# First layer of a two-layer graph network: y kept as three 16-bit parts, split on GpSimd, and summed with six 16-bit products a column instead of two 32-bit ones

## What was changed

Each value of y is kept as three bf16 parts whose sum is y: ScalarE copies the PSUM tile once in 32 bits and once in bf16 (the first part); GpSimd then subtracts the first part, copies the rest to bf16 (the second) and subtracts again (the third), three operations of 128x512 per pair of tiles, 25 pairs, each waiting for the one before. The store of a pair waits for the third. Rows of `y_d` grow from 1024 to 1536 bytes. The column one-hots are bf16, and each of the two products of a column becomes three, one per part, summed in PSUM. The operation on `jumps` keeps its place on GpSimd but comes behind the split of the eighth pair; the tiles ahead of the sort's transpose shrink to 0 to 36, and the transpose of `goes_row` comes at tile 33. The last ScalarE copies of the sort wait for the last store of y, whose parts share their place. The diff, without the lists of semaphore names:

```diff
--- before.py
+++ after.py
@@ -79,7 +79,9 @@
     OH = COLS // 2
     MASKED = 9
     EARLY = 6
-    GOES_AT, Q_AT = 35, 40
+    GOES_AT, Q_AT = 33, 36
+    JUMPS_AT = 8
+    YW = 3 * D // 2
     assert WW <= P and COLS <= KR and OH <= 512 and E <= P * KR and NP_ * 512 < 2 ** 24
     assert WW * HC < HIGH and HIGH * HIGH <= 2 ** 24 and KR < HIGH and NPAIR <= 16
     assert OH % 4 == 0 and OH <= 512 and NT - 1 - Q_AT <= NBT // 2 and 2 * NBT * PP <= P
@@ -89,7 +91,7 @@
 
     edge_rows_d = dram("edge_rows_d", [KP, 4 * P], F32)
     step_tile_d = dram("step_tile_d", [KP], I32)
-    y_d = dram("y_d", [NP_, D], F32)
+    y_d = dram("y_d", [NP_, YW], F32)
     ha_d = dram("ha_d", [NP_ - P, R * AW], F32)
     x1_d = dram("x1_d", [NP_, D], F32)
     kl_d = dram("kl_d", [KP * H, KW], F32)
@@ -107,7 +109,7 @@
             return ctx.enter_context(nc.semaphore(name))
 
         nodes = sb("nodes", [P, NT * AW], F32)
-        RW = 25600
+        RW = 25888
         region = sb("region", [P, RW], F32)
         ZW = 4864 + NT * RH
         edge_z = sb("edge_z", [P, ZW], F32)
@@ -198,6 +200,9 @@
         w_f = view(region, 10 * KR, KR)
         masks = [view(region, GA + KR // 2 * t, KR // 2).bitcast(BF16) for t in range(NPAIR)]
         cells_i = view(region, RW - COLS, COLS).bitcast(I32)
+        y_words = [view(local_t, 0, 2, YW), view(region, RW - COLS, 2, YW)]
+        y_parts = [w.bitcast(BF16).rearrange("p t (k n) -> p t k n", k=3) for w in y_words]
+        assert 2 * YW <= COLS and 2 * YW <= KP
         assert GA + NPAIR * KR // 2 <= RW - COLS
         win = [view16(region, GA, TB, WW)] + [view16(region, GA + TB * WW // 2 * n, TB // 2, WW, 2) for n in range(1, 4)]
         at = [view16(region, GA + 2 * TB * WW + TB * HC * n, 2, TB // 2, HC, 2) for n in range(3)]
@@ -258,9 +263,11 @@
         x_two = [view(region, o + 2 * D * h, 2, D) for h in range(2)]; o += 4 * D
         h_out = view(region, o, R, AW); o += R * AW
         h_rows = [h_out] + [view(region, o + R * AW * n, R, AW) for n in range(2)]
-        assert 2 * R * AW <= 4 * D * RING
-        rows0 = [view(region, o + 4 * D * n, 4, D) for n in range(RING)]; o += 4 * D * RING
-        sel0 = [view(region, o + 4 * SPAN * n, 4, SPAN) for n in range(SEL)]; o += 4 * SPAN * SEL
+        assert 2 * R * AW <= 4 * YW * RING
+        rows0 = [view(region, o + 4 * YW * n, 4, YW) for n in range(RING)]; o += 4 * YW * RING
+        parts0 = [w.bitcast(BF16).rearrange("p u (k n) -> p u k n", k=3) for w in rows0]
+        sel0 = [view(region, o + 2 * SPAN * n, 2 * SPAN).bitcast(BF16).rearrange("p (u n) -> p u n", u=4) for n in range(SEL)]
+        o += 2 * SPAN * SEL
         assert o <= RW
         o = 2 * COLS
         xts = [view(edge_z, o + 2 * DC * P * h, 2, DC, P) for h in range(2)]; o += 4 * DC * P
@@ -336,7 +343,7 @@
             scaled exps w_turned w_ready aparts sel_made acc_zero msgs segs added den_made rden_made res_made sum_made
             x2_ps fin_made""".split()
         (pads_set, edges_in, acol_in, w_in, iotas, setup, sort_ps, sort_in, y_ps, y_done, y_kept, bt_made, masked,
-         counted, v_made, goes_made, cells_made, scans, summed, wp_made, split_made, grids_made, at_made, at_filled, win_v, win_a, moved,
+         counted, v_made, goes_made, y_split, scans, summed, wp_made, split_made, grids_made, at_made, at_filled, win_v, win_a, moved,
          halves_made, s_near, s_made, o_ps, y_ready, segs0, sel0_near, sel0_made, added0, pool_turns, rows_stored,
          firsts_made, step_rows, steps_stored, tables_ps, tables_out, local_out, lasts_io, near_kept, firsts_io,
          kl_kept, links_io, links_made, wT_in, relu_made, stats_made, stats_seen, aggr_made, veps_made, rstd_made,
@@ -1124,9 +1131,9 @@
                         sp.dma_start(w_last[n], W[R - 2 + n].rearrange("(c p) f -> p c f", p=P)).then_inc(w_in, 16)
                 if it + 2 < ITN:
                     load_chunk(it + 2)
-                sp.wait_ge(y_kept, 2 * it + 2)
+                sp.wait_ge(y_split, 3 * it + 3)
                 sp.dma_start(y_d[2 * it * P:2 * it * P + 2 * P, :].rearrange("(t p) n -> p t n", p=P),
-                             y_two[it % 2]).then_inc(y_stored[it % 2], 16)
+                             y_words[it % 2]).then_inc(y_stored[it % 2], 16)
 
 
             sp.wait_ge(pads_set, 6)
@@ -1312,8 +1319,21 @@
                                          bass.IndirectOffsetOnAxis(ap=i_i[:, b:b + 1], axis=0),
                                          bounds_check=KP - 1, oob_is_err=True).then_inc(step_rows, 16)
 
-            g.wait_ge(goes_made, 1)
-            g.tensor_tensor(jumps, jumps, wd[:, 1, :].unsqueeze(1).to_broadcast([P, WW, BK]), ALU.mult).then_inc(goes_made, 1)
+            def split(it):
+                y, parts = y_two[it % 2], y_parts[it % 2]
+                g.wait_ge(y_kept, 4 * it + 4)
+                g.tensor_tensor(y, y, parts[:, :, 0, :], ALU.subtract).then_inc(y_split, 1)
+                g.wait_ge(y_split, 3 * it + 1)
+                g.tensor_copy(parts[:, :, 1, :], y).then_inc(y_split, 1)
+                g.wait_ge(y_split, 3 * it + 2)
+                g.tensor_tensor(parts[:, :, 2, :], y, parts[:, :, 1, :], ALU.subtract).then_inc(y_split, 1)
+
+            for it in range(ITN):
+                if it == JUMPS_AT:
+                    g.wait_ge(goes_made, 1)
+                    g.tensor_tensor(jumps, jumps, wd[:, 1, :].unsqueeze(1).to_broadcast([P, WW, BK]),
+                                    ALU.mult).then_inc(goes_made, 1)
+                split(it)
 
             for h in range(2):
                 g.wait_ge(y_stored[h], 16 * ((ITN + 1 - h) // 2))
@@ -1380,8 +1400,10 @@
                 par, h = tile // 2 % 2, tile % 2
                 a.wait_ge(y_ps, tile + 1)
                 if tile >= 4 and h == 0:
+                    a.wait_ge(y_split, 3 * (tile // 2) - 3)
                     a.wait_ge(y_stored[par], 16 * ((tile // 2 - 2) // 2 + 1))
                 a.copy(y_two[par][:, h, :], ps[:, tile % 2, 0:D]).then_inc(y_kept, 1)
+                a.copy(y_parts[par][:, h, 0, :], ps[:, tile % 2, 0:D]).then_inc(y_kept, 1)
                 a.copy(sums0[:, tile * D:(tile + 1) * D], ps[:, tile % 2, D:2 * D]).then_inc(y_done, 1)
 
             near_turns = [0]
@@ -1448,6 +1470,7 @@
                     a.copy(bucket_row[0:1, 512:KR], ps[0:1, 7, 0:KR - 512]).then_inc(sort_in, 1)
 
             a.wait_ge(o_ps, NBT)
+            a.wait_ge(y_stored[1], 16 * (ITN // 2))
             for h in range(2):
                 a.activation(cells_i[:, h * OH:(h + 1) * OH], ps[:, 4 + h, 0:OH], ACT.Copy, scale=128.0).then_inc(sort_in, 1)
 
@@ -1692,8 +1715,9 @@
                     if c:
                         t.wait_ge(added0, 4 * (c - 1) + u + 1)
                     for h in range(2):
-                        mm = t.matmul(ps[:, u, h * D:(h + 1) * D], lhsT=sel0[c % SEL][:, u, h * P:(h + 1) * P],
-                                      rhs=rows0[c % RING][:, u, :], start=True, stop=True)
+                        for k in range(3):
+                            mm = t.matmul(ps[:, u, h * D:(h + 1) * D], lhsT=sel0[c % SEL][:, u, h * P:(h + 1) * P],
+                                          rhs=parts0[c % RING][:, u, k, :], start=(k == 0), stop=(k == 2))
                     mm.then_inc(segs0, 1)
 
             def small_weights():
```

More of the change, by code:

```diff
@@ L329, in graph_layers @@
         names = """pads_set edges_in acol_in w_in iotas setup sort_ps sort_in y_ps y_done y_kept bt_made masked counted v_made
-            goes_made cells_made scans summed wp_made split_made grids_made at_made at_filled win_v win_a moved halves_made s_near s_made
+            goes_made y_split scans summed wp_made split_made grids_made at_made at_filled win_v win_a moved halves_made s_near s_made
             o_ps y_ready segs0 sel0_near sel0_made added0 pool_turns rows_stored firsts_made step_rows steps_stored
```

## What the kernel has to compute

```python
def reference(x, src, dst, edge_type_8, L0_gnn_w0, L0_gnn_w1, L1_gnn_W, L1_gnn_attn_src, L1_gnn_attn_dst):
    # first layer: dst, src = edge_index[0], edge_index[1] in here, so rows are fetched by one end, summed by the other
    w0_features = vertex_features @ w0
    w1_features = vertex_features @ w1
    neighbours = segment_sum(w1_features[src], dst, num_segments=N)
    x = _layernorm(x + relu(w0_features + neighbours))
    # second layer: 8 relations, 8 heads of 32 features
    h_all = einsum('nf,rof->rno', x, W).reshape(r, n, h, d)
    scores = leaky_relu(h_all[edge_type, src] . attn_src + h_all[edge_type, dst] . attn_dst)
    w = softmax of scores over the edges of each dst
    x = _layernorm(x + segment_sum(h_all[edge_type, src] * w, dst))
    return x
```

## Baseline

| | |
|---|---|
| measured, median of 3 | 2757.4 us (2753.84 to 2758.85) |
| the profiled execution's own time | 2753.55 us |
| its span | 2751.7 us |
| mean granted TensorE clock | 0.899 |
| busy over the span | PE 2313.8 us (84%), DVE 1940.6 (71%), POOL 1845.2 (67%), ACT 1620.0 (59%) |
| 600 to 800 us, busy of 200 | PE 199.02, POOL 155.21, ACT 131.73, DVE 117.16; clock 1.00; DMA share 0.48, 158 GB/s |
| 50 to 100 us, busy of 50 | DVE 47.39, PE 43.81, ACT 18.79, POOL 4.33 |
| 130 to 160 us, busy of 30 | DVE 28.16, PE 24.67, ACT 16.31, POOL 0.00 |
| 540 to 570 us | DMA share 0.92, 303 GB/s |

### Profiler output for the unedited kernel

The page is one execution under the profiler, slowest core; times in us unless marked ns, Lnnn a source line. Parts: engine busy times, 40 slices in busy tenths (PEclk is TensorE's granted clock), DMA queues, the critical chain, the costliest instruction groups (busy, mean ns, idle before and its releaser), DMA issues. The chain is left out here.

```text
span 2751.7 us, 38107 instructions
## 1 busy us (share of the span) xinstructions
PE 2313.8 (84%) x9936; PEld 1653.4 (60%) x9936; DVE 1940.6 (71%) x4273; ACT 1620.0 (59%) x3465; POOL 1845.2 (67%) x1875
## 2 busy tenths in 40 slices
PE   8786789999999999999987678788788777887775
PEld 3454666677777777777764555555556555665541
DVE  9896566555565555555552688788888888888887
ACT  4563555566666666666654565666566556655643
POOL 1003577777777777777752777777777777777735
PEclk9897799999999999999997788888888888889888
DMA  5202346854444444444464444554455445445535
GB/s 154 66 22 94 105 133 143 231 185 161 153 161 153 161 154 145 159 151 157 153 134 163 138 138 138 149 139 138 138 147 142 138 138 150 138 138 140 140 90 159
DMA packets 177777, 387.53 MB, mean 141 GB/s; under 512 B 42669, under 2 KB 106867, under 8 KB 171042
## 3 DMA queue, kind: packets, MB, share of 16 engines
q0 software_dynamic: 83888, 233.09, 30.9%
q1 hardware_dynamic: 86626, 99.05, 11.7%
q10 hardware_dynamic: 7056, 52.99, 4.9%
HBM read 302.96 MB, written 82.03 MB: 140 GB/s over the span
## 5 line engine op out<-in xcount | busy, mean ns | idle before, releaser
L1303 POOL DMA_INDIRECT region<-y_d,edge_z x856 | 876.7, 1024 | 468.4 <-issue 235.1
L1348 POOL DMA_INDIRECT region<-ha_d,idx_t x880 | 894.5, 1016 | 311.1 <-issue 231.3
L777 DVE TENSOR_TENSOR nodes<-ps,nodes 128x512 f32 x856 | 591.9, 691 | 505.1 <-PE ps L1695 383.7
L1695 PE MATMUL ps<-region 128*128 128x256 f32 x3424 | 795.1, 385 | 74.2 <-DMA region<-y_d,edge_z 23.1
L1695 PEld LDWEIGHTS ps<-region 128*128 128x128 f32 x3424 | 650.7, 193 | 250.2 <-issue 121.7
L1811 PE MATMUL ps<-region 128*128 128x264 f32 x1760 | 628.3, 489 | 153.0 <-DVE nodes L895 122.4
L1811 PEld LDWEIGHTS ps<-region 128*128 128x128 f32 x1760 | 352.9, 227 | 349.5 <-DVE nodes L895 236.0
L895 DVE TENSOR_TENSOR nodes<-ps,nodes 128x264 f32 x880 | 372.3, 423 | 54.2 <-DVE nodes L895 43.3
L1461 ACT ACTIVATE region<-iota_n,edge_z 128x256 f32<-128x256 f32 x856 | 364.7, 499 | 53.3 <-PE ps L1695 49.3
L1745 PE MATMUL ps<-region,edge_z 128*128 128x512 f32 x784 | 363.0, 592 | 4.2 <-ACT edge_z L1491 2.7
L1503 ACT COPY region<-ps 128x512 f32<-128x512 f32 x196 | 114.7, 587 | 342.9 <-PE ps L1745 292.3
(11 more groups left out here) (265 smaller groups left out, 1872.2 us busy)
## 6 DMA issues: line engine op xcount, KB each, us to landing
ha_d<-region ACTq DMA_DIRECT2D x49, 1056.0 KB, 4.7
region<-near_d SPq DMA_DIRECT2D x55, 512.0 KB, 5.0
region<-ha_d,idx_t POOLq DMA_INDIRECT x880, 3.3
region<-y_d,edge_z POOLq DMA_INDIRECT x856
edge_z<-level_d SPq DMA_DIRECT2D x55, 136.0 KB, 3.3
kl_d<-region SPq DMA_DIRECT2D x8, 903.0 KB, 15.4
edge_z<-kl_d SPq DMA_DIRECT2D x55, 129.0 KB, 2.3
y_d<-edge_z SPq DMA_DIRECT2D x25, 256.0 KB, 3.2
```

The lines of the kernel that those rows point to most:

```text
L777: v.tensor_tensor(into, ps[:, u, :], into, ALU.add).then_inc(added0, 1)
L1303: g.indirect_dma_start(rows0[c % RING][:, u, :], None, y_d, bass.IndirectOffsetOnAxis(ap=y_idx[:, k:k + 1], axis=0), bounds_check=node_bou ...
L1348: g.indirect_dma_start(rows[s][:, k, :], None, ha_rows, bass.IndirectOffsetOnAxis(ap=idx_t[:, B * b + k:B * b + k + 1], axis=0), bounds_ch ...
L1695: mm = t.matmul(ps[:, u, h * D:(h + 1) * D], lhsT=sel0[c % SEL][:, u, h * P:(h + 1) * P], rhs=rows0[c % RING][:, u, :], start=True, stop=True)
```

## Forecast, written ahead of the run

The prediction took GpSimd to set the pace in the first layer's sum and the cost to lie in the sort. Its terms, -6, +3, +8 and +4, sum to +9 us, giving 2766 us, range 2748 to 2786.

## Timing with the edit

Slower: a run takes 1.1% more time than it did.

The changed kernel took 2784.31 us (median of 6 runs, 2782.2 to 2786.75) against 2753.3 us for the kernel before (6 runs, 2751.88 to 2758.85). The ratio is 1.0108, with a 95% interval of 1.0095 to 1.0121: about 30 us slower. The forecast was 2766 us, 9 us slower, with a range of 2748 to 2786; the measured time lies inside it, near its upper end. The profiled execution took 2781.42 us, its span 2779.6 us, mean granted TensorE clock 0.883.

What follows compares the result with a forecast made beforehand.

Steps and rivals of the forecast that it cites:

- The pace of the sum: First layer's sum: GpSimd's gathers set 1.32 us a column, so 856 columns take about 1130 us whatever TensorE does.
- TensorE's relief: First layer's sum: six 16-bit products of 256 take about 0.83 us a column, removing only short stalls, -6 us.
- the wider rows: Gathers of y: issue not slowed, but more bytes around 540 to 570 us and at the weights' load, +3 us.
- The price of the operations: GpSimd in the sort: an operation of 512 elements about 1.4 us, three 4.1 with their waits.
- The path of the pairs: Sort: a pair of tiles takes about 4.3 us instead of 3.45, over 18 pairs, less moved pairs and slack: about +8 us.
- VectorE beside GpSimd: Sort: VectorE, over 90% busy, may be slowed by GpSimd working beside it, +4 us.

## Afterwards

### Why the forecast had the side right and the size wrong

The changed kernel took 2784.31 us, 30 us more than before, because GpSimd's three operations a pair of tiles held VectorE up in the sort, where VectorE sets the time. Shown: with the three operations taken out of the changed kernel it took 2754.49 us, a ratio of 0.9984 to the kernel before; with the same operations on memory of their own, and neither the stores nor ScalarE waiting for them, the ratio was 1.0081; and the kernel before with only these operations added, waited for by nobody, was at 1.0107, as slow as the whole change (1.0108). With operations that write SBUF and read nothing (`iota`) in their place, as long together, it was at 1.0016.

The step that failed is the forecast's term for VectorE slowed by GpSimd beside it: +4 us, where the runs showed about 27. The other terms came out near their size. That the measured time still fell inside the forecast's range, 2748 to 2786 us, is owed to the width of the range and to the 2757.4 us it started from, where six runs of the kernel before gave 2753.3; the change itself was three times the forecast one.

- **The pace of the sum: right.** The forecast said that GpSimd's gathers set 1.32 us a column whatever TensorE does, that rows of 1536 bytes would not slow them, and that TensorE's relief only removes short stalls, 6 us. The pace stayed at 1.32 us. TensorE's work on the products fell from 411.3 to 335.0 us in 600 us, and its waiting for gathered rows rose from 9.9 to 76.5. From first to last gather the time fell by 4.0 us, 1179.5 to 1175.5. Without the split the rest of the change gained 0.16%, 4 us, where the forecast had 6 us of relief less 3 for the wider rows. This is where the expected benefit of cheaper products went: to an engine that was not the one that ended the stage.
- **The price of the operations: right in size, partly by luck.** The forecast took 1.4 us for an operation of 512 elements, three 4.1 with waits, from the 6.96 us of the operation on 2600 elements. Alone, the three take 1.15, 0.61 and 1.15 us, 2.9 together; in the changed kernel they last up to 2.96, 3.13 and 2.75, and 4.36 together in the mean of 25 pairs. The 6.96 us were themselves a stretched duration: the same operation took 5.25 us in the changed kernel with its three operations moved to memory of their own. So the price already held the contention on GpSimd's side, while VectorE's side of it was missing. The GPSIMD Engine Reference of the Trainium skill, section "Elementwise — side-by-side cycle accounting", gives 2.6 cycles an element for two inputs; at its 1.2 GHz that is an estimate of 1.1 us for 512, which the trace's 1.15 us fits.
- **The path of the pairs, +8 us: near its size, but not the main cost.** The forecast held that TensorE's tiles, slowed by the split and the stores, would reach the sort's second transpose late. They did: TensorE came to it at 120.5 us, 5.2 us after VectorE was ready. With the operations on memory of their own and waited for by nobody, TensorE was idle for 25.96 us before that transpose, and it still started at 117.8 us. All in all the waits cost 0.27%, 7 us, on top of the contention, with an interval from nothing to twice that. With the 4 us of gain this term would have left some 3 us, an estimate, so the forecast's clear "slower" came true through the term that it had too small.
- **VectorE beside GpSimd: the mis-sized term, +4 us forecast, about 27 measured** (0.0081 + 0.0016 of 2755 us). The forecast knew that VectorE was over 90% busy there and treated the contention as a surcharge on top. It is nearly the whole result: 27 us of contention and 7 of waits, less 4 of gain. The nine counting operations took 15.0 us instead of 9.2; thirteen scans (128x896, two SBUF inputs) 36.0 instead of 30.7; short operations of 25 elements, normally 0.18 us, took up to 1.08 when one of GpSimd's ran. VectorE's chain to the last cast ahead of the second transpose came 19.4 us late, though nearly none of that shows as idle time: VectorE counts as busy while it is held up.
- **The loop behind it.** From the second transpose to the first gather the changed kernel took 8.8 us more (159.1 instead of 150.3). VectorE's column one-hots, 60 operations, took 29.4 us there instead of 23.7, single ones up to 1.34 us instead of 0.44; that is 5.7 of it. These have one SBUF input, and the loop also took 7.8 us more with GpSimd's iotas in the kernel before, so its loss is not shown to come from GpSimd's reading.

The kernel before already showed the price. Its only GpSimd operation of this kind, 6.96 us at 47.37, stood beside a scan of 5.82 us at 50.39, of which the forecast made no use:

```profile
47.20 2.08 DVE L546 TENSOR_TENSOR_SCAN ps<-ones,region 128x896 f32<-128x896 f32 x1
49.20 1.16 DVE L538 COPY_PREDICATED region<-region,ps 128x896 f32<-128x896 int16 x1
50.39 5.82 DVE L546 TENSOR_TENSOR_SCAN ps<-ones,region 128x896 f32<-128x896 f32 x1
```

GpSimd's operation ended at 54.33 us; the scan, begun at 50.39, ended at 56.21, 1.88 us later. The row reads as if it stood still for nearly 4 us and then did its usual work of about 2.1. VectorE lost 3.7 us beside 6.96 us of GpSimd's work; at that rate the forecast's own 18 pairs of 4.1 us ahead of the transpose would cost it some 40 us, an estimate that overshoots the 27 measured but is far from 4.

The SBUF page of the Trainium skill (SBUF — State Buffer), section "Who interferes with whom", states that VectorE and GpSimd share one pair of SBUF ports as an exclusive lock, that a VectorE operation with two SBUF inputs contends only with a GpSimd operation that reads SBUF, and that one with at most one SBUF input outside the two-port modes does not contend. The runs agree: scans and counting operations (two SBUF inputs) were stretched by reading operations and not by GpSimd's iotas, which read nothing (30.7 us for 13 scans, as before); the predicated copies from PSUM stayed at 1.15 us in every kernel; casts in SBUF were stretched by iotas too (1.23 us instead of 0.63). That these casts, and the one-hots of the loop, ran in a two-port mode no trace shows.

### What to carry to other kernels

Work put on an idle GpSimd is not free where VectorE sets the time: price it as VectorE time, by looking in the trace for VectorE operations that ran beside one of GpSimd's, and comparing their duration with that of the same line alone. Contention inside an engine's busy time is not in any idle column; the spread of one line's durations (minimum against mean) shows it. And before work is moved to relieve an engine, check that this engine ends the stage: here TensorE's 76 us of relief in 600 turned into waiting.

### What the runs showed of the hardware

- VectorE and GpSimd held each other up, either way: a VectorE scan of 2.08 us begun during a GpSimd operation lasted 5.82 us and ended 1.88 us after it, and a GpSimd cast of 0.61 us lasted 2.22 beside a scan.
- Which operations collide depends on how they read: GpSimd iotas, 58 us of 70 busy, cost the kernel 0.16%; reading operations, 55 us of 70 busy, cost 1.07%. VectorE's operations of two SBUF inputs kept their length beside iotas; casts of one input did not (1.23 us instead of 0.63). VectorE's reduction of 2600 elements (2.84 us) and its predicated copies (1.15 us) kept their length in all kernels.
- An indirect gather of 128 rows is issued every 1.32 us with rows of 1024 and of 1536 bytes alike, with the DMA engines busy 0.48 and 0.65 of the time from 600 to 800 us.
- Three bf16 products of 128x256 into one PSUM area cost 335.0/896 = 0.37 us (2688 records in 600 us), where one f32 product cost 411.3/904 = 0.45 us (1808 records, two to a product), at granted clocks of 0.97 and 1.00 in turn.
